# A graph-attention layer on eight cores: reciprocal root on GpSimd, fewer clock-keeping matmuls, and a branch behind the last store

**Profile.** The page is one execution under the profiler, slowest core; times in us unless marked ns, Lnnn a source line. Parts: engine busy times, 40 slices in busy tenths (PEclk is TensorE's granted clock), DMA queues, the critical chain, the costliest instruction groups (busy, mean ns, idle before and its releaser), DMA issues.

```text
span 208.1 us, 4689 instructions; the slowest of 8 cores (205.9 to 208.1 us)
## 1 busy us (share of the span) xinstructions
PE 196.3 (94%) x1686; PEld 172.1 (83%) x1686; DVE 168.9 (81%) x562; ACT 157.5 (76%) x364; POOL 0.9 (0%) x9
## 2 busy tenths in 40 slices
PE   8099999999999999999999999999999999999990
PEld 8089988788888888888888888888888888888870
DVE  0478989999999999999999999999999663034451
ACT  2578899999989989998999899899989200044441
POOL 1000000000000000000000000000000000000000
PEclk9759999999999999999999999999999999999998
DMA  5999999999989977998798689675520000001111
GB/s 48 326 308 336 313 321 334 316 326 334 323 257 255 348 233 246 291 298 305 227 326 298 216 288 340 213 296 198 202 87 3 0 0 3 0 13 41 55 50 57
DMA packets 7658, 43.86 MB, mean 211 GB/s; under 512 B 848, under 2 KB 1872, under 8 KB 2640
## 3 DMA queue, kind: packets, MB, share of 16 engines
q1 hardware_dynamic: 7632, 43.52, 64.5%
HBM read 42.47 MB, written 1.05 MB: 209 GB/s over the span
## 4 chain that ended last, share of the span: by engine, by line
PE 77%; DMA 10%; ACT 6%; SPq 2%; DVE 1%; issue 1%; DVEq 0%
PE acc L949 24%; PE acc L946 24%; PE acc L947 24%; DMA arena<-adj_columns 10%; PE acc L981 4%; ACT arena L407 3%; ACT arena L439 1%; PE acc L972 1%; ACT arena L456 1%; SPq L348 1%; SPq L345 1%; DVE arena L691 1%; ACT act_out L419 0%; ACT act_out L425 0%; DVE dot_out L631 0%
## 5 line engine op out<-in xcount | busy, mean ns | idle before, releaser
L949 PE MATMUL acc<-arena 128*128 128x257 f16 x512 | 139.5, 275 | 0.0
L946 PE MATMUL acc<-arena 128*128 128x257 f16 x512 | 138.7, 272 | 0.6 <-DVE arena L691 0.6
L947 PE MATMUL acc<-arena 128*128 128x257 f16 x512 | 139.0, 272 | 0.0
L691 DVE SCALAR_TENSOR_TENSOR arena<-r_bc,u_word,arena 128x1024 f32<-128x1024 f32 (+1 forms) x65 | 82.1, 1263 | 5.0 <-PE acc L949 4.3
L407 ACT ACTIVATE arena<-arena 128x1024 bf16<-128x1024 int32 x64 | 66.6, 1042 | 1.1 <-DMA arena<-adj_columns 1.1
L946 PEld LDWEIGHTS acc<-arena 128*128 128x128 f16 x512 | 50.4, 98 | 7.6 <-DVE arena L691 1.4
L947 PEld LDWEIGHTS acc<-arena 128*128 128x128 f16 x512 | 49.6, 97 | 8.2
L949 PEld LDWEIGHTS acc<-arena 128*128 128x128 f16 x512 | 49.7, 97 | 6.5
L456 ACT ACTIVATE arena<-arena,value_scale 128x256 f16<-128x256 f32 x64 | 30.2, 494 | 0.0
L631 DVE SCALAR_TENSOR_TENSOR dot_out<-arena,wa_bc 128x256 bf16<-128x256 f32 x72 | 29.2, 416 | 1.1 <-ACT wa_bc L461 1.1
L679 DVE SCALAR_TENSOR_TENSOR arena<-arena,value_scale 128x256 f16<-128x256 f32 x64 | 29.6, 474 | 0.0
(11 more groups left out here) (64 smaller groups left out, 99.2 us busy)
## 6 DMA issues: line engine op xcount, KB each, us to landing
arena<-adj_columns SPq DMA_DIRECT2D x32, 1024.0 KB, 7.8
arena<-x_nodes SPq DMA_DIRECT2D x7, 1024.0 KB, 10.2
x_own<-x_nodes SPq DMA_DIRECT2D x4, 256.0 KB, 6.9
out_rows<-out_rows_sb SPq DMA_DIRECT2D x8, 128.0 KB, 1.8
score_sb<-w_columns_attn SPq DMA_DIRECT2D x1, 258.0 KB, 7.9
w_sb<-w_rows SPq DMA_DIRECT2D x1, 256.0 KB, 13.3
```

Of the source, the lines that this page charges most:

```text
L691: nc.vector.scalar_tensor_tensor(out=word[:, j % WORD_RING, rows], in0=r_bc[:, rows], scalar=u_word[:, j:j + 1], in1=mask[:, j % MASK_RING ...
L946: nc.tensor.matmul(sums, high, value_high, start=(j == 0), stop=False)
L947: last = nc.tensor.matmul(sums, rest, value_high, start=False, stop=False)
L949: last = nc.tensor.matmul(sums, high, value_rest, start=False, stop=(j == TILES - 1))
```

**Timings so far.**

| what | before |
|---|---|
| median of 3 runs | 209.05 us (209.03 to 209.22) |
| the profiled execution | 209.9 us, of which the span is 208.1 us on core 2, the slowest |
| spans of the eight cores | 205.9 to 208.1 us, granted TensorE clock 0.975 to 0.988 |
| TensorE matmuls (PE) | busy 196.3 us, 94% of the span |
| VectorE (DVE), ScalarE (ACT) | busy 168.9 us and 157.5 us |
| GpSimd (POOL) | busy 0.9 us, 9 instructions |

**Task.**

```python
# x: (8192, 256) f32; adj: (8192, 8192) of 0/1; W: (256, 256); attn: (512, 1)
h0 = maximum((x - mean(x)) / sqrt(var(x) + 1e-5), 0)
h  = h0 @ W
s1 = h @ attn[:256, 0]
s2 = h @ attn[256:, 0]
e  = leaky_relu(s1[:, None] + s2[None, :], 0.2)
e  = where(adj > 0, e, -9e15)
out = x + elu(softmax(e, axis=1) @ h)
```

**Patch.** Three things are changed. The root of a group is one `pow` with exponent -0.5 on GpSimd, which counts on a semaphore of its own; on VectorE only the two operations that make `var_eps` are left of the 13 steps, and they stand together at the middle of the group ahead. The second run of clock-keeping matmuls has 14 instead of 22. And every engine that branches (SyncE, ScalarE, VectorE, TensorE) waits for all eight stores just ahead of its branch, where only SyncE did.

```diff
-NORM_STEPS = 4 + 3 * NEWTON_STEPS
+NORM_STEPS = 2
-WARM_FIRST, WARM_SECOND, WARM_THIRD = 12, 22, 8
+WARM_FIRST, WARM_SECOND, WARM_THIRD = 12, 14, 8
...
         def in_general(eng, flag, hinted, general):
+            eng.wait_ge(out_stored, 16 * OWN)
             name = f"general_{eng.engine.value}"
             eng.br_eq(flag, 0, on_true=name + "_end", on_false=name).branch_hint(hinted, "LikelyTaken")
...
                 sync.dma_start(out_dram[t], out_rows[:, t, :]).then_inc(out_stored, 16)
-            sync.wait_ge(out_stored, 16 * OWN)
...
-            pool.wait_ge(const_ready, 4)
+            pool.memset(neg_half[:, :], -0.5).then_inc(const_ready, 1)
+            pool.wait_ge(const_ready, 5)
...
+            for n in range(GROUPS):
+                pool.wait_ge(chain_step, chain_before(n) + NORM_STEPS)
+                pool.tensor_tensor(rstd[:, group_of(n)], var_eps[:, group_of(n)], neg_half[:, :], ALU.pow) \
+                    .then_inc(rstd_ready, 1)
...
-                elif i == 2:
-                    op = nc.vector.tensor_scalar(seed[:, g], var_eps[:, g].bitcast(I32), 1, None,
-                                                 ALU.logical_shift_right)
-                elif i == 3:
-                    op = nc.vector.tensor_scalar(rstd[:, g].bitcast(I32), seed[:, g], -1.0, RSQRT_SEED,
-                                                 ALU.mult, ALU.add)
-                elif i % 3 == 1:
-                    op = nc.vector.tensor_tensor(newton[:, g], rstd[:, g], rstd[:, g], ALU.mult)
-                elif i % 3 == 2:
-                    op = nc.vector.scalar_tensor_tensor(out=newton[:, g], in0=newton[:, g], scalar=-0.5,
-                                                        in1=var_eps[:, g], op0=ALU.mult, op1=ALU.mult)
-                else:
-                    op = nc.vector.scalar_tensor_tensor(out=rstd[:, g], in0=newton[:, g], scalar=1.5,
-                                                        in1=rstd[:, g], op0=ALU.add, op1=ALU.mult)
...
             def finish_s2(p):
                 dve.wait_ge(s2_dotted, PARTS[p][1])
-                dve.wait_ge(chain_step, chain_normed(p))
+                dve.wait_ge(rstd_ready, max(p, 1))
...
-            for _ in range(NORM_STEPS - GROUP):
-                norm_step(0, next(steps))
+            for i in range(NORM_STEPS):
+                norm_step(0, i)
             for k in range(GROUP):
                 dot_s1(k)
-                norm_step(0, next(steps))
             dve.wait_ge(s1_dotted, GROUP)
-            dve.wait_ge(chain_step, NORM_STEPS)
+            dve.wait_ge(rstd_ready, 1)
...
-                    if normed:
-                        norm_step(n, next(steps))
-                        if k == GROUP // 2:
-                            norm_step(n, next(steps))
+                    if more and k == GROUP // 2:
+                        norm_step(n, 0)
+                        norm_step(n, 1)
...
                     if normed:
-                        norm_step(n, next(steps))
                         for i in DOTTED_IN[k]:
                             dot_s2(n, i)
-                            norm_step(n, next(steps))
```

More of the change, by code:

```diff
@@ L46 @@
 LN_EPS = 1e-5
-RSQRT_SEED = float(0x5F3759DF)
-NEWTON_STEPS = 3
 MASKED = 9e15
@@ L100, in build_program @@
         ones = sb("ones", [PART, PART], FP32)
+        neg_half = sb("neg_half", [PART, GROUP], FP32)
         ln_weight = sb("ln_weight", [PART, 1], FP32)
@@ L114, in build_program @@
         var_eps = sb("var_eps", [PART, TILES], FP32)
-        seed = sb("seed", [PART, TILES], I32)
-        newton = sb("newton", [PART, TILES], FP32)
         rstd = sb("rstd", [PART, TILES], FP32)
@@ L210, in build_program @@
         chain_step = sem("chain_step")
+        rstd_ready = sem("rstd_ready")
         mean_ready = sem("mean_ready")
@@ L482, in _ @@
                 squares_by_act(1, k)
-            act.wait_ge(const_ready, 5)
+            act.wait_ge(const_ready, 6)
             act.wait_ge(s1_ready, 1)
@@ L707, in _ @@
             means(GROUP - 2, GROUP, FIRST_STEPS - 1)
-            steps = iter(range(NORM_STEPS))
-            for _ in range(NORM_STEPS - GROUP):
-                norm_step(0, next(steps))
+            for i in range(NORM_STEPS):
+                norm_step(0, i)
             for k in range(GROUP):
                 dot_s1(k)
-                norm_step(0, next(steps))
             dve.wait_ge(s1_dotted, GROUP)
-            dve.wait_ge(chain_step, NORM_STEPS)
+            dve.wait_ge(rstd_ready, 1)
             nc.vector.tensor_tensor(s1_own[:, :], raw_s1[:, :], rstd[:, 0:OWN], ALU.mult).then_inc(s1_ready, 1)
@@ L924, in _ @@
             keep_clock_up(WARM_SECOND)
-            pe.wait_ge(const_ready, 5)
+            pe.wait_ge(const_ready, 6)
             pe.wait_ge(r_word_ready, 2)
```

**Estimate beforehand.** The prediction took TensorE to bound the kernel, leaving only the start of the sums and the tail to matter: 209.05 - 0.45 + 0.1 = 208.7 us, range 208.2 to 209.6.

**Outcome.** Change in run time: +0.38%.

The changed kernel takes 209.94 us (median of 12 runs, 209.37 to 210.43) against 209.18 us for the kernel before on the same chip (12 runs): ratio 1.0038, 95% interval 1.0026 to 1.0050. It is slower by about 0.8 us. The profiled execution took 210.43 us; its span is 208.5 us on core 0, the slowest.

A forecast was written before the change was run, and what follows sets the result against it.

The forecast's parts named there:

- TensorE bounds this kernel: Whole kernel: TensorE runs back to back through the sums, waiting for VectorE once, 0.6 us; only start and tail matter.
- The tail term: Behind the last store: four engines now branch together, estimated to cost 0 to 0.3 us.
- The way to the other side: Tail: other engines' branches, formerly hidden under the store, come in full behind it, some 1 us, giving 209.6; slower had chance 0.25.
- the landing of the last store sets the end both ways: Tail: SyncE already waited 2.4 us for the last store, so its landing sets the end before and after.
- The gain at the start: Start of the sums: fewer clock-keeping matmuls, less what ScalarE gives back, entered in the sum as 0.45 us faster.
- the transposes would come about 0.9 us earlier: Start: fourteen matmuls end near 17.6 us, so the eight transposes, begun at 19.42 us before, can begin about 0.9 us earlier.
- ScalarE's copy of r gives half of it back: Start: ScalarE copies r only after exponentials ending at 19.52 us, leaving about 0.5 us of the gain.
- The half microsecond that VectorE saves in group 0: Group 0: dropping Newton steps finishes s1 about half a microsecond earlier, but ScalarE has no idle time, so r hardly moves.
- one later wait: Later groups: VectorE has slack except at TensorE's one wait for it on the slowest core; perhaps 0.35 us saved there.
- The power itself fits: GpSimd: no row prices the power; with about 4.9 us in group 0 and many more later, it was taken to fit.

**Why the prediction was wrong.**

The prediction was 208.7 us, within 208.2 to 209.6; the kernel took 209.94 us.

The main cause of the slower time is VectorE's branch at the end. From the branch to the engine's drain it took 3.77 us, mean of the cores, against 0.63 us before, and the last store no longer covers it: before, VectorE's drain came 2.6 us ahead of SyncE's branch on the mean core (203.63 and 206.19 us), now 3.8 us behind it (207.38 and 203.61). Two parts of the change go with it. Without the Newton steps VectorE's code is 88 recorded instructions shorter, and the last piece of code on q14 ahead of the branch comes before the hint (571st or 572nd and 582nd recorded instruction) and not after it (698th and 670th). And with the wait the branch stands behind the last store. With the wait on SyncE alone the delay was still 3.20 us, and the kernel took 207.97 us; with the wait in the old code there was none, and it took 208.48 us. With the hint moved ahead of that piece the changed kernel took 207.71 us, and with 88 useless writes in place of the steps 207.03 us, both with a branch of 0.63 us. In the old code a later hint alone brought 3.10 us.

What is shown is an order and a delay that goes with it: of the eight kernels that were profiled, VectorE's branch took 2.9 to 4.0 us, core by core, in the three where no piece came on q14 between hint and branch, and 0.63 us in the five where one did. Moving the hint or changing the length moved both together. Why is not shown. From VectorE's branch to the end, q14 brought four pieces on each core in the three kernels with the delay, and three in the five without it. But in the changed kernel three of the four had ended 1.8 to 2.4 us ahead of the drain, and the fourth started 0.6 to 0.7 us behind it, so at least 1.8 us of each delay is not spent on the pieces of q14; what fills it is not seen.

Without the delay the changed kernel took 207.03 and 207.71 us in these two runs, below the stated range: the prediction had put the gains too low as well. In the profiled executions of the kernel before and the changed one, the last store was issued 1.61 us earlier and landed 0.97 us sooner, which hid most of the 3.29 us lost behind SyncE's branch.

Point by point:

- That TensorE bounds the kernel, so that only the start of the sums and the tail matter, held. From the start of the sums to the issue of the last store it took 181.7 us before and 181.5 us after on the mean core, so a gain at the start comes through.
- The tail term, 0 to 0.3 us for four engines that branch together, is the step that failed. It had no row for it, and it put nothing on VectorE's branch with the shorter code. What follows SyncE's branch grew by 3.29 us. The way to the other side that was named, branches that lay hidden under the store and now lie open behind it, some 1 us, had the place right and a third of the size, but not the reason: in the old kernel with every engine waiting, VectorE's branch lay open too and still took 0.63 us, so the cost was not hidden before but new.
- That the landing of the last store sets the end both ways failed twice: VectorE sets it after, and the landing itself changed. With every engine waiting, the store landed 1.73 to 1.79 us behind its issue in four kernels; with SyncE alone waiting, 2.66 to 2.76 us in four others. The wait alone, put into the old code, is worth 0.4% (ratio 0.9958, 0.9935 to 0.9981). In the four with SyncE alone waiting, two or three pieces of code started between the store's issue and SyncE's branch on every core (before, core 0: 204.0 and 204.1 us on q14, with the issue at 203.2 and the branch at 206.0); in the other four none did on any core. That they are what held the store up would fit, and was not tested by itself.
- The gain at the start was put at 0.45 us and was 1.42 us (sums at 21.72 and 20.30, mean core). Of this, 0.89 us is a shorter way from r, which every weight needs, to the first sum (3.72 to 2.83 us). The other 0.5 us is that r itself was ready earlier, which lies within the spread of single executions. That the transposes would come about 0.9 us earlier was right: they begin 0.15 us behind r instead of 1.06. That ScalarE's copy of r gives half of it back was mis-sized: the copy begins 0.74 us sooner behind r (1.70 to 0.96 us), and 0.89 us reach the first sum. The 14 matmuls alone, in the old code, shortened the same way to the same 2.83 us and gave 0.7% (ratio 0.9930, 0.9908 to 0.9953).
- The half microsecond that VectorE saves in group 0 was taken not to reach r, and 0.35 us was allowed for one later wait. On the mean core r was ready at 17.48 to 18.00 us in the four kernels with the power on GpSimd and at 17.45 to 18.00 us in the four without, so a gain from the power can't be told from the spread of single executions; the 0.35 us was not tested.
- The power itself fits, as was taken: it took 1.65 us in group 0, where the prediction counted 4.9 us before the result is needed.

**What to carry to other kernels.**

When instructions are taken out of an engine that ends in a branch, look at the branch and the drain behind it in the new trace. Here 88 instructions less on VectorE put its hint behind the last piece of code on q14, and the branch took 3.77 instead of 0.63 us; with the hint ahead of that piece it took 0.63 us again. More time between hint and branch was no help: the delay was there with 32.6 us in the changed kernel, and not with 30.6 us in the padded one. A wait that moves several engines' branches behind the last store went with a store that landed in 1.76 instead of 2.76 us in the old code, but it lays open whatever those branches cost, 3.77 us of VectorE in the changed kernel. Matmuls whose results nobody reads belong in the sum of the start like any other work: with 22 of them the transposes began 1.06 us behind r in the kernel before, with 14 they began 0.15 us behind it.

**What the runs showed of the hardware.**

- VectorE's branch around the general path took 0.63 us to the drain when a piece of code had come on q14 between the branch's hint and the branch, and 2.9 to 4.0 us when none had (five and three kernels, eight cores each).
- With the same 56 recorded instructions from hint to branch, one piece came on q14 in the old kernel and none in the changed one; with 88 writes ahead of the hint one came again, and the branch took 0.63 instead of 3.77 us. In the old kernel with the hint 35 instructions later (the 705th instead of the 670th) none came, and the branch took 3.10 us.
- From the issue of the last store, 128 KB, to SyncE's branch, which waits for it, took 1.73 to 1.79 us on the mean core while the other engines waited too, and 2.66 to 2.76 us while they branched (four kernels each).
- GpSimd's power of 8 elements on each of 128 partitions took 1.65 to 1.81 us, eight times in the changed kernel's run (core 0). A Newton step of VectorE beside the dot products took 0.08 us to the start of the next dot product (core 2 of the kernel before, 13.41 to 13.49 us).
